# A decoder layer: the root of cross-attention's norm moved behind two exponentials on ScalarE

**Trace summary.** The page is one execution under the profiler, slowest core; times in us unless marked ns, Lnnn a source line. Parts: engine busy times, 40 slices in busy tenths (PEclk is TensorE's granted clock), DMA queues, the critical chain, the costliest instruction groups (busy, mean ns, idle before and its releaser), DMA issues. The chain is left out here.

```text
span 686.2 us, 13492 instructions
## 1 busy us (share of the span) xinstructions
PE 604.9 (88%) x4340; PEld 380.5 (55%) x4340; DVE 490.2 (71%) x916; ACT 428.3 (62%) x822; POOL 242.1 (35%) x223
## 2 busy tenths in 40 slices
PE   2688999999999999999996675889999999999996
PEld 0444555554545555555552231468788888888542
DVE  3534786796896877968776564888878777677566
ACT  2455666866668667766674343456787787777324
POOL 2111333332341332423314120044667666664300
PEclk9899999999999999999998756899999999999998
DMA  9101010020110200100100200448999889997393
GB/s 312 50 16 47 1 47 15 2 63 16 32 31 15 61 15 31 31 15 15 32 1 1 107 15 22 185 147 310 323 333 325 303 305 319 321 317 227 117 424 133
DMA packets 25281, 87.22 MB, mean 127 GB/s; under 512 B 5214, under 2 KB 5854, under 8 KB 20512
## 3 DMA queue, kind: packets, MB, share of 16 engines
q1 hardware_dynamic: 18592, 68.18, 28.5%
q0 software_dynamic: 6656, 18.62, 8.6%
HBM read 74.20 MB, written 14.42 MB: 129 GB/s over the span
## 5 line engine op out<-in xcount | busy, mean ns | idle before, releaser
L1049 POOL TENSOR_TENSOR q_e<-q_e,qrec 128x512 f32<-128x512 f32 x64 | 66.8, 1043 | 165.2 <-DVE qrec L903 158.7
L1690 DVE SCALAR_TENSOR_TENSOR w_l<-gu_raw,w_h 128x1024 f16<-128x1024 f32 x52 | 61.5, 1222 | 38.7 <-ACT w_h L1453 38.7
L1845 POOL DMA_INDIRECT y_rows<-ysb,at_y x52 | 70.6, 1357 | 26.1 <-issue 15.1
L1837 POOL DMA_INDIRECT xg<-x_rows,at_x x52 | 51.0, 981 | 75.4 <-DVE at_x L1720 34.3
L898 DVE TENSOR_REDUCE qsum<-q_e 128x8 f32<-128x512 f32 x64 | 43.3, 676 | 26.3 <-ACT q_e L685 25.9
L693 ACT ACTIVATE x_q<-px 128x512 f32<-128x512 f32 x64 | 38.0, 594 | 38.2 <-PE pf L514 26.2
L501 PE MATMUL px<-ident,q_e 128*128 128x128 f32 x256 | 43.7, 296 | 18.9 <-POOL q_e L1049 18.6
L665 ACT ACTIVATE k_e<-pk,kmx 128x512 f32<-128x512 f32 x64 | 44.1, 689 | 23.5 <-DVE kmx L880 23.2
L685 ACT ACTIVATE q_e<-q_e 128x512 f32<-128x512 f32 x64 | 40.3, 630 | 28.9 <-DVE q_e L893 28.9
L1453 ACT ACTIVATE w_h<-gu_raw 128x1024 f16<-128x1024 f32 x52 | 51.8, 1045 | 0.8 <-DMA gu_raw<-wgu_dram 0.5
L501 PEld LDWEIGHTS px<-ident,q_e 128*128 128x128 f32 x256 | 29.6, 147 | 38.3 <-POOL q_e L1049 26.0
(11 more groups left out here) (314 smaller groups left out, 1498.0 us busy)
## 6 DMA issues: line engine op xcount, KB each, us to landing
gu_raw<-wgu_dram SPq DMA_DIRECT2D x26, 1024.0 KB
dn_raw<-wdn_dram SPq DMA_DIRECT2D x26, 512.0 KB, 6.5
y_at<-y_rows SPq DMA_DIRECT2D x3, 1024.0 KB, 16.8
xt_st<-xt_dram SPq DMA_DIRECT2D x8, 256.0 KB, 2.8
ctx_st<-ctx_dram SPq DMA_DIRECT2D x8, 256.0 KB, 2.6
x_st<-x_dram SPq DMA_DIRECT2D x8, 256.0 KB, 2.8
ctxt_st<-ctxt_dram SPq DMA_DIRECT2D x8, 256.0 KB, 2.7
x_rows<-xres SPq DMA_DIRECT2D x8, 256.0 KB, 2.0
```

The costliest lines, as they stand in the source:

```text
L1049: pool.tensor_tensor(q, q, qrec[:, u, :].unsqueeze(2).to_broadcast([128, XH, XD]), ALU.mult).then_inc(s_qnorm, 1)
L1690: dve.scalar_tensor_tensor(w_l[:, s, lo:hi], gu_raw[:, s, lo:hi], WS, w_h[:, s, lo:hi], ALU.mult, ALU.subtract).then_inc(s_gul, 1)
L1837: pool.indirect_dma_start(xg[0:LANES, q], None, x2_rows, bass.IndirectOffsetOnAxis(ap=at_x[0:LANES, column:column + 1], axis=0)).then_inc( ...
L1845: pool.indirect_dma_start(y_rows, bass.IndirectOffsetOnAxis(ap=at_y[0:LANES, q:q + 1], axis=0), ysb[0:LANES, q], None, bounds_check=B * S ...
```

**Old kernel.**

| what | value |
|---|---|
| median of three runs | 689.93 us (688.51 to 690.32) |
| the profiled execution: its time, its span | 688.08 us, 686.2 us |
| busy share of the span: PE, DVE, ACT, POOL | 88%, 71%, 62%, 35% |
| mean granted clock of PE, share of full speed | 0.957 |
| root of the cross-attention norm: logarithm, exponential (median of 8 each) | 702 ns, 632 ns |

**Computes.**

```python
def _L0_xattn_ref(x, context, Wq, Wkv, Wout, b_out, g):
    # B, N = 8, 512; 8 heads of 64; x and context reshaped to (8, 64, 512)
    q = jnp.einsum('oc,bcn->bon', Wq, x)
    k, v = jnp.split(jnp.einsum('oc,bcn->bon', Wkv, context), 2, axis=1)
    q = softmax(split_heads(q), axis=-2) * scale     # over the 64 rows of a head
    k = softmax(split_heads(k), axis=-1)             # over the 512 columns
    ctx = jnp.einsum('bhdn,bhen->bhde', k, split_heads(v))
    out = jnp.einsum('bhde,bhdn->bhen', ctx, q).reshape(b, h * e, n)
    out = jnp.einsum('oc,bcn->bon', Wout, out) + b_out[None, :, None]
    mean, var = jnp.mean(out, axis=1, keepdims=True), jnp.var(out, axis=1, keepdims=True)
    return (out - mean) * jax.lax.rsqrt(var + 1e-05) * g

x = _layernorm(x + attention(x, Wq, Wk, Wv, Wo))            # 32 query heads, 8 key heads
x = _layernorm(x + _L0_xattn_ref(x, ctx_4096, ...))
x = _layernorm(x + experts(x, gate_w, Wg, Wu, Wd, ...))     # 4 of 16 experts and a shared one
```

**Modification.** ACT's `root_o` of unit 5 is issued behind `k_exp` and `q_exp` of that unit. Before, it stood ahead of both; nothing else in the program differs, and every semaphore counts as it did.

```diff
                         if k_runs(u, attend, own):
                             k_out(*k_tile(j, u))
                         if prev:
-                            if u == 5:
-                                root_o(j - 1)
                             if u == 6:
                                 root2(j - 1)
                         if own and u == 0:
                             root1(j)
                         if attend:
                             k_exp(j + 1, u)
                         if q_runs(j, u, 0, own, prev):
                             q_exp(qj, qu)
+                        if prev and u == 5:
+                            root_o(j - 1)
                         if attend == 2 and u == x_unit(j):
                             split_x(j + 2)
```

**Predicted.** The prediction took a chain through DVE in units 5 to 7 to bound the kernel, although PE is busiest. A root 1.19 us later in six iterations summed to 7.1 us, so 697.0 us, with a range of 693.0 to 700.0 us.

**Outcome.** The kernel now needs 0.57% more time.

The changed kernel takes 693.21 us (median of five, 690.88 to 695.14) against 689.63 us (687.09 to 690.32): 0.6% slower, ratio 1.0057 with a 95% interval of 1.003 to 1.0083, or 2.1 to 5.7 us. The profiled execution took 690.88 us with a span of 689.0 us, 2.8 us more than before; its busy shares are those of before, and its mean granted clock is 0.960.

The account below looks back on a forecast made before the run.

Parts of the forecast that it names:

- the exponentials ahead of the root cost 1.19 us of its time: ACT, unit 5, j = 1 to 6: the root ends at 215.06 us in place of 213.87 us, 1.19 us later.
- the norm on DVE sets the pace: Units 5 to 7: DVE's list holds the norm ahead of the next sums and maxima, so scaling, projection and next iteration shift 1.19 us.
- PE's next key product no longer waited: PE's key product starts earlier (0.59 us wait), but the gain ends in a wait; rival: it counts, 6 x 0.59 = 3.5 us less.
- DVE works without a gap behind the root: DVE, from the norm's first product (213.90 us) to self-attention's scaling (221.38 us): no marked gap, so the full 1.19 us passes on.
- The forecast sum: Full delay in the iterations j = 1 to 6: 6 x 1.19 = 7.1 us, so 697 us.
- nothing changes behind j = 6: Iterations j = 7 and 8: nothing counted for either.
- Its reason: At j = 7 only the query's exponential is there, while ACT waits for the variance anyway; at j = 8 neither exponential.

**Why the prediction was right in direction and about double in size.**

**The main cause.** The kernel became slower because the root of cross-attention's norm ends later on ACT, and DVE, which runs its list in order, stands idle for it and passes the delay to all that it holds behind the norm. DVE's wait for the root grew from 1.35 to 2.54 us, and a middle iteration of the first stage from 44.69 to 45.74 us. Over the six iterations this costs 5.6 us, of which a shorter iteration j = 7 gives some 2 us back in the traces. The length follows the root's place: with one exponential ahead of it 45.2 us, with two 45.74 us, with three 46.65 us where the clock was full; with the move only in the last two iterations the others stayed at 44.7 us and the whole at 688.21 us against 688.05 us.

**That the exponentials ahead of the root cost 1.19 us of its time, and that the norm on DVE sets the pace:** held. DVE's wait grew by 1.19 us. That PE's next key product no longer waited (0.59 us before) did not make the iteration shorter.

**That DVE works without a gap behind the root, so that an iteration loses all of the 1.19 us:** failed. DVE's maximum of the query tile had itself waited for PE, 0.13 us in the middle iterations (no idle time stood in the row; only the distance of two starts shows it) and some 0.46 us in j = 1 and 6. That query product does not hang on the root. Counted from the scaling of the iteration before, PE starts it after 40.74 us before and 40.35 us behind the change, while DVE comes to its maximum 1.2 us later; so the wait is used up, and the loss is 1.05 us four times and 0.72 us twice. The forecast sum of 6 x 1.19 = 7.1 us was 5.6 us in both traces of the changed kernel.

**That nothing changes behind j = 6:** failed, by a term that the sum did not have. Its reason held: in j = 7 DVE waited 2.33 us for the root before and 2.32 us behind the change, since the root there waits for the variance in any case. But in j = 7 the product over the context took 5.28 and 4.71 us in the two traces of the kernel before, with the granted clock falling to the lower of its levels (1.2 GHz in place of 2.4 GHz), and 3.65 us in both traces of the changed one, at the full clock; the iteration is 1.6 to 2.0 us shorter. PE had been idle for 1.0 and 1.6 us shortly ahead of that product in each of these traces, so the length of these waits does not tell the cases apart. The move inside j = 7 is not the reason, since with it alone the product took 5.35 us. Nor is it a matter of the root's place alone: with the change and the query tile's sum put ahead of the norm on DVE it fell again (4.57 us). What in the work ahead of j = 7 decides it was not settled.

**The size of both terms in the whole time.** Single executions bear the account out. In the traces of the two kernels and of their variants, an execution with a mean clock of 0.960 had no fall in that product, one of 0.955 to 0.958 had one. The mean counts a fall wherever it lies: the second trace of the kernel before, at 0.955, has one more near 38 us, and with the root behind three exponentials the mean was 0.953 with none in that product. Of 33 executions of the kernel before in one series, 8 had a mean clock of 0.960 or more and took 686.4 us in the mean, the other 25 took 688.8 us. Of 10 executions of the changed kernel in that series, 9 had 0.960 or more and took 691.8 us. At like clocks the change therefore costs 5.4 us, close to the 5.6 us of the iterations; over all executions it costs 3.6 to 3.9 us. How often each kernel pays for the fall is less certain. On that chip 42 of all 54 executions of the kernel before were below 0.960, and 1 of 10 of the changed one; but in the first measurement of the changed kernel it was 3 of 5, and these took 694.0 us in the mean where the other two took 691.2 us. That the mean clock stands for this one fall in executions without a trace is inferred.

**Where the clock changes.** The Trainium skill, page "TensorE: Matmul & The Clock Gate", section "What's actually happening", says that the monitor's window runs freely and is not reset when a kernel starts, so that the place of a change of clock varies between runs. The traces agree that the place varies: in the two of the kernel before the product took 5.28 and 4.71 us with the same instructions ahead of it, and in the second the transposes ahead of it were slow as well (1.12 us for 0.67 us).

**The range.** The forecast of 697.0 us was 3.8 us above the median of 693.21 us, which lies just inside the low end of the range, 693.0 us. That it lies inside is luck: three of its five executions had a mean clock below 0.960, and ten more executions of the changed kernel had a median of 691.74 us, below the range (the kernel before had 688.05 us beside them). The six iterations alone would have brought 689.63 + 5.6 = 695.2 us.

**What to carry to other kernels.**

Before an instruction is moved back in one engine's list, look at what its consumer's engine holds behind the consumer: in an in-order list one late input delays everything after it, whichever stage it belongs to. A chain of instructions that stand close in the trace may still hide waits below what is marked as idle, so compare the distance of starts with the durations and with the same pair elsewhere, before the full delay is counted. Where the engine under the clock gate has waits in the last iterations, count a term (here up to about 2 us) for a fall of its clock on either side, and compare executions at like mean clocks.

**What the runs showed of the hardware.**

With PE's work the same, one fall of the granted clock cost up to 1.7 us in the product where it fell (3.65 to 5.35 us), and by the mean clocks, as far as they tell, it came in 42 of 54 executions of one order of ACT's instructions and in 4 of 15 of another. With the root three exponentials late the clock also fell three times in the iterations j = 2 to 6 (near 177, 225 and 365 us), where every other kernel's trace showed 1.00.

DVE's product of the norm, which reads two tiles of SBUF, took 1.44 us instead of 0.75 us when POOL's 1.04 us product, also on SBUF, had started 0.15 us ahead of it, and 1.35 us when POOL had started 0.23 us ahead: either way it ended 1.58 to 1.59 us behind POOL's start; DVE's maxima out of PSUM, beside the same POOL instruction in the changed kernel, kept their 0.68 and 0.69 us.

The Trainium skill, page "SBUF — State Buffer", section "Who interferes with whom", has the rule for this: a VectorE instruction with two SBUF inputs contends with a GpSimd instruction that reads SBUF, and the order of issue decides which of the two is blocked. The trace agrees in kind: DVE, which came second, was the one delayed. The 0.69 us that DVE lost are less than the 0.89 us that POOL's instruction still had to run by its row.
